# First router beside the end of the scan: its first quarter moved into the last two scan units

## The diff under test

The first router is routed quarter by quarter. Quarter 0 of the mamba output is normed, added to x, normed again, chosen and ranked inside the loop of the last two units (14 and 15), with its TensorE work as four more bank tasks of unit 15; half of quarter 1 is prepared there too. Beta is added once, at the start, into the place that the C products take later (`kept`), and the sums are stored to DRAM (`x_beta`); the late load of x reads them back, three quarters in unit 14 and one in unit 15. The last unit has 3 spread and 13 turned states in place of 8 and 8. The norm of the router goes from VectorE to ScalarE (`act_norm`, with a small `shift` on VectorE). GpSimd's indirect writes of quarters 0 and 1 are put between its other work. `dve_stats`, `pool_rstd` and `pool_put` are as before; `choose(0)` and `place(0)` wait for the bank tasks.

```diff
 SPREAD = (0, 2, 4, 7, 8, 9, 13, 15)
 
+SPREAD_OF = {UNITS - 1: (3, 8, 13)}
+
 
 def is_turned(s):
-    return s % STATE not in SPREAD and s >= AHEAD
+    return s % STATE not in SPREAD_OF.get(s // STATE, SPREAD) and s >= AHEAD
...
+    if u == UNITS - 1:
+
+        tasks += [(("tok", 0, 0), [10]), (("tok", 1, 0), [10]), (("log", 0, 0), [11]), (("cnt", 0, 0), [13])]
     return tasks
...
@@ -443,19 +478,33 @@
                     out=dispatched[f], out_offset=bass.IndirectOffsetOnAxis(ap=put_at[:, j:j + 1], axis=0),
                     in_=rows_out[:, j, :], in_offset=None).then_inc(sem(f"e{f}_put"), 16)
 
+        def pool_gamma(pool, q):
+            pool.wait_ge(sem("n1_out"), q + 1)
+            nc.gpsimd.tensor_tensor(yo[:, tiles_of(q), :], yo[:, tiles_of(q), :],
+                                    rows[:, 0:1, :].broadcast_to([P, TQ, D]), ALU.mult).then_inc(sem("n1_gamma"), 1)
+
         def pool_route(pool):
-            for i in range(QUARTERS + 3):
-                for q in (range(2) if i == 0 else (i + 1,)):
-                    if q >= QUARTERS:
-                        continue
-                    pool.wait_ge(sem("n1_unit"), q + 1)
-                    nc.gpsimd.tensor_tensor(yo[:, tiles_of(q), :], yo[:, tiles_of(q), :],
-                                            rows[:, 0:1, :].broadcast_to([P, TQ, D]), ALU.mult).then_inc(
-                        sem("n1_gamma"), 1)
-                if i < QUARTERS:
-                    pool_rstd(pool, "e0", i, 1)
-                if 0 <= i - 3:
-                    pool_put(pool, 0, range(TQ * (i - 3), TQ * (i - 2)))
+            def puts(q, k):
+                pool_put(pool, 0, range(TQ * q + 2 * k, TQ * q + 2 * k + 2))
+
+            pool_gamma(pool, 1)
+            puts(0, 0)
+            pool_rstd(pool, "e0", 1, 1)
+            pool_rstd(pool, "n1", 2, 0)
+            puts(0, 1)
+            puts(0, 2)
+            pool_gamma(pool, 2)
+            pool_rstd(pool, "n1", 3, 0)
+            puts(0, 3)
+            pool_rstd(pool, "e0", 2, 1)
+            pool_gamma(pool, 3)
+            for k in range(4):
+                puts(1, k)
+                if k == 0:
+                    pool_rstd(pool, "e0", 3, 1)
+            for q in (2, 3):
+                for k in range(4):
+                    puts(q, k)
             pool_own(pool)
...
+            for j in range(TQ * q + n * part, TQ * q + n * part + n):
+                last = nc.scalar.activation(tokn[:, j, :], src[:, j, :], ACT.Identity,
+                                            scale=rstd[:, which, j:j + 1], bias=shift[:, which, j:j + 1])
+            if part == parts - 1:
+                last.then_inc(sem(f"{name}_out"), 1)
 
         def act_route(act):
-            for i in range(QUARTERS + 2):
-                for q in (range(2) if i == 0 else (i + 1,)):
-                    if q >= QUARTERS:
-                        continue
-
-                    act.wait_ge(sem("n1_shift"), q + 1)
-                    for j in range(TQ * q, TQ * q + TQ):
-                        last = nc.scalar.activation(yo[:, j, :], yo[:, j, :], ACT.Identity,
-                                                    scale=rstd[:, 0, j:j + 1], bias=shift[:, 0, j:j + 1])
-                    last.then_inc(sem("n1_unit"), 1)
-                if 0 <= i - 1 < QUARTERS:
-                    for g in (2 * i - 2, 2 * i - 1):
-                        act_tokens(act, 0, g)
-                if 0 <= i - 2:
-                    act_probs(act, 0, i - 2)
+
+            act_norm(act, "e0", x, 1, 1, 0)
+            act_norm(act, "n1", yo, 2, 0, 0)
+            act_tokens(act, 0, 2)
+            act_tokens(act, 0, 3)
+            act_norm(act, "n1", yo, 3, 0, 0)
+            act_norm(act, "e0", x, 2, 1, 0)
+            act_probs(act, 0, 1)
+            act_tokens(act, 0, 4)
+            act_tokens(act, 0, 5)
+            act_norm(act, "e0", x, 3, 1, 0)
+            act_probs(act, 0, 2)
+            act_tokens(act, 0, 6)
+            act_tokens(act, 0, 7)
+            act_probs(act, 0, 3)
 
         def act_experts(act, f):
...
@@ -531,21 +587,18 @@
 
             return choose, place
 
-        def dve_route(dve, link):
-            choose, place = dve_router(dve, link, 0)
-            for i in range(QUARTERS + 3):
-                if i < QUARTERS:
-                    dve.wait_ge(sem("n1_gamma"), i + 1)
-                    dve.wait_ge(sem("x_beta"), QUARTERS)
-                    link(nc.vector.tensor_tensor(x[:, tiles_of(i), :], x[:, tiles_of(i), :],
-                                                 yo[:, tiles_of(i), :], ALU.add))
-                    dve_stats(dve, link, "e0", x, i)
-                if 0 <= i - 1 < QUARTERS:
-                    dve_apply(dve, "e0", x, tokn, i - 1, 1)
-                if 0 <= i - 2 < QUARTERS:
-                    choose(i - 2)
-                if 0 <= i - 3:
-                    place(i - 3)
+        def dve_route_in(dve, link, q):
+
+            dve.wait_ge(sem("n1_gamma"), q + 1)
+            dve.wait_ge(sem(f"x_in{q}"), 32)
+            link(nc.vector.tensor_tensor(x[:, tiles_of(q), :], x[:, tiles_of(q), :], yo[:, tiles_of(q), :], ALU.add))
+            dve_stats(dve, link, "e0", x, q)
+
+        def dve_shift_of(dve, name, q, which):
+            dve.wait_ge(sem(f"{name}_rstd"), q + 1)
+            nc.vector.scalar_tensor_tensor(out=shift[:, which, tiles_of(q)], in0=mv[:, tiles_of(q), 0], scalar=-1.0,
+                                           in1=rstd[:, which, tiles_of(q)], op0=ALU.mult, op1=ALU.mult).then_inc(
+                sem(f"{name}_shift"), 1)
 
         def dve_experts(dve, link, f):
...
@@ -975,11 +1055,17 @@
                     sp.dma_start(dst, src).then_inc(sem("slots_empty"), 16)
                 if k == 10 and u + 1 < UNITS:
                     sp_c_row(sp, u + 1)
-                if u == UNITS - 1 and k in (8, 10, 12, 14):
-                    q = k // 2 - 4
+
+                if u == UNITS - 2 and k >= 13:
+                    q = (2, 3, 0)[k - 13]
+                    if q == 2:
+                        sp.wait_ge(sem("m_scan"), STATE * u + 8)
                     if q == 0:
-                        sp.wait_ge(sem("m_scan"), STATE * u)
-                    sp.dma_start(x[:, TQ * q:TQ * q + TQ, :], x_dram[q]).then_inc(sem(f"x_in{q}"), 16)
+                        sp.wait_ge(sem("m_dA"), STATE * (u + 1))
+                    sp.dma_start(x[:, tiles_of(q), :], x_beta[q]).then_inc(sem(f"x_in{q}"), 16)
+                if u == UNITS - 1 and k == 6:
+                    sp.wait_ge(sem("m_scan"), STATE * u)
+                    sp.dma_start(x[:, tiles_of(1), :], x_beta[1]).then_inc(sem("x_in1"), 16)
 
             sp.wait_ge(sem("m_ysum"), NSTEP)
...
             nc.gpsimd.memset(slots[:], 0.0).then_inc(sem("rows_zero"), 1)
-            for q in range(QUARTERS):
-                pool_rstd(pool, "n0", q, 0)
             def add_beta(q):
 
-                pool.wait_ge(sem(f"x_in{q}"), 32)
-                xq = x[:, TQ * q:TQ * q + TQ, :]
-                nc.gpsimd.tensor_tensor(xq, xq, rows[:, 1:2, :].broadcast_to([P, TQ, D]), ALU.add).then_inc(
-                    sem("x_beta"), 1)
-
+                pool.wait_ge(sem(f"x_in{q}"), 16)
+                nc.gpsimd.tensor_tensor(kept(q), x[:, tiles_of(q), :], rows[:, 1:2, :].broadcast_to([P, TQ, D]),
+                                        ALU.add).then_inc(sem("x_beta"), 1)
+
+            pool_rstd(pool, "n0", 0, 0)
+            pool_rstd(pool, "n0", 1, 0)
+            pool.wait_ge(sem("rows_in"), 16)
+            add_beta(0)
+            pool_rstd(pool, "n0", 2, 0)
+            pool_rstd(pool, "n0", 3, 0)
...
@@ -1024,6 +1117,8 @@
                     pool.wait_ge(sem(f"m_c{s % C_RING}"), 16 * (s // C_RING + 1))
                     if s >= RING:
                         pool.wait_ge(sem("m_ysum"), s - RING + 1)
+                    if s == 0:
+                        pool.wait_ge(sem("x_kept"), 16 * QUARTERS)
                     nc.gpsimd.tensor_tensor(
                         halves_of(hC[:, s % RING]), halves_of(hs[:, s % RING]),
                         Cs[:, s % C_RING, :].rearrange("p (h t) -> p h t", h=1).broadcast_to([P, HALVES, UT]),
@@ -1034,17 +1129,16 @@
                         pool_dt(pool, u + 1)
                     if u + 1 < UNITS and k == 7:
                         pool_du(pool, u + 1)
-                    if u == UNITS - 1 and k in (8, 12):
-                        add_beta((k - 8) // 4)
-            for q in (2, 3):
-                add_beta(q)
-
-
-            nc.gpsimd.tensor_copy(rows_out[:, :, D], route[:, EXPERTS + TILES:EXPERTS + 2 * TILES]).then_inc(
-                sem("own_rows"), 1)
+                    if u == UNITS - 2 and k == 10:
+                        pool_rstd(pool, "n1", 0, 0)
+                    if u == UNITS - 2 and k == 15:
+                        pool_gamma(pool, 0)
+                    if u == UNITS - 1 and k == 2:
+                        pool_rstd(pool, "e0", 0, 1)
```

(132 more changed lines are left out.)

74 lines of the change are left out of this document (51 added, 23 removed).

## The computation

```python
x = L0_attn_a_x
x = x + attn_a(_layernorm(x))   # two mamba directions: yo = yf + flip(yb); ln_gamma*(yo-mu)/sqrt(var+eps) + ln_beta
x = x + ffn(_layernorm(x))      # mixture of experts, below
x = x + attn_b(_layernorm(x))
x = x + ffn(_layernorm(x))

# attn_a, the recurrence, 16 states for each of 256 inner channels
h = dA_t * h + dBu_t
y = einsum('bdn,bn->bd', h, C_t)

# ffn
tokens = layer_norm(inputs)
logits = tokens @ gate_weight.T
probs, top1 = softmax(logits), argmax(logits)
onehot = one_hot(top1, 8)
rank_e = cumsum(onehot, axis=0) - onehot      # how many earlier tokens chose the same expert
rank = sum(rank_e * onehot, -1)
keep = rank < CAPACITY
dispatch = zeros((8, CAPACITY, 128)).at[top1, slot].add(tokens * keep[:, None])
h = gelu(einsum('ech,ehi->eci', dispatch, wi))
expert_out = einsum('eci,eih->ech', h, wo)
out = residual + weight[:, None] * expert_out[top1, slot]
```

## Where the time went without the edit

| what | before |
|---|---|
| time, median of 3 | 1234.08 us |
| the profiled execution's own time, and its span | 1232.7 us, 1230.7 us |
| busy: PE, DVE, ACT, POOL | 953.8, 1021.2, 895.1, 947.6 us |
| last scan step starts | 802.09 us |
| first and last indirect write of the first router start | 857.76 us, 897.13 us |
| rows read back from DRAM start | 900.41 us |
| granted clock of TensorE, 830 to 890 us, as a share of the full one | 0.50 |

### One profiled run, no edit

The page is one execution under the profiler, slowest core; times in us unless marked ns, Lnnn a source line. Parts: engine busy times, 40 slices in busy tenths (PEclk is TensorE's granted clock), DMA queues, the critical chain, the costliest instruction groups (busy, mean ns, idle before and its releaser), DMA issues.

```text
span 1230.7 us, 17148 instructions
## 1 busy us (share of the span) xinstructions
PE 953.8 (78%) x5961; PEld 723.4 (59%) x5961; DVE 1021.2 (83%) x1350; ACT 895.1 (73%) x1620; POOL 947.6 (77%) x541
## 2 busy tenths in 40 slices
PE   5789999999999999999999977735264568887281
PEld 2366776776776776766766766635264235666281
DVE  6499999999999999999999999989233899874241
ACT  2699999999999999999999997632032566564130
POOL 3299999999999999999999998874754354345543
PEclk9799999999999999999999989875577679999586
DMA  5224424325333223323323333431113000000115
GB/s 160 70 70 139 122 87 134 116 94 131 111 96 101 90 84 98 93 82 103 87 88 96 88 91 89 137 123 47 53 59 92 1 0 1 1 9 27 35 55 151
DMA packets 76565, 101.91 MB, mean 83 GB/s; under 512 B 7256, under 2 KB 40920, under 8 KB 76096
## 3 DMA queue, kind: packets, MB, share of 16 engines
q1 hardware_dynamic: 73408, 94.46, 26.0%
q0 software_dynamic: 3072, 6.36, 1.5%
HBM read 85.49 MB, written 15.30 MB: 82 GB/s over the span
## 4 chain that ended last, share of the span: by engine, by line
DVE 36%; issue 23%; PE 22%; POOL 8%; ACT 7%; DMA 2%; POOLq 0%; DVEq 0%; SPq 0%; ACTq 0%
DVE r L1383 17%; DVE PS L1377 7%; PE PS L675 3%; PE PS L696 3%; PE PS L732 3%; POOL dispatched L442 2%; PE PS L432 2%; ACT work L874 2%; PE PS L421 2%; POOL wi L1027 2%; ACT wo L858 2%; DVE work L1475 2%; PE PS L771 1%; ACT rows_out L606 1%; PE PS L373 1%
## 5 line engine op out<-in xcount | busy, mean ns | idle before, releaser
L1027 POOL TENSOR_TENSOR wi<-r,work 128x1024 f32<-128x1024 f32 x256 | 600.6, 2363 | 49.8 <-DVE r L1383 49.7
L1383 DVE TENSOR_TENSOR_SCAN r<-wo,PS 128x1024 f32<-128x1024 f32 x256 | 573.3, 2276 | 6.1 <-PE PS L675 1.5
L696 PEld LDWEIGHTS PS<-ident,wi 128*128 128x128 f32 x2048 | 234.2, 141 | 84.6 <-issue 65.8
L696 PE MATMUL PS<-ident,wi 128*128 128x128 f32 x2048 | 270.2, 275 | 4.4 <-POOL wi L1027 2.7
L874 ACT ACTIVATE work<-work,bT 128x256 f32<-128x256 f32 x508 | 215.3, 496 | 0.2
L858 ACT ACTIVATE wo<-work,acols 128x510 f32<-128x510 f32 x256 | 169.2, 712 | 8.0 <-DVE r L1383 5.6
L858 ACT ACTIVATE wo<-x,acols 128x510 f32<-128x510 f32 x256 | 167.6, 710 | 1.6 <-DVE x L1362 1.3
L675 PE MATMUL PS<-ident,work 128*128 128x128 f32 x1016 | 139.0, 281 | 37.4 <-DVE r L1383 36.7
L675 PEld LDWEIGHTS PS<-ident,work 128*128 128x128 f32 x1016 | 114.1, 143 | 55.1 <-DVE r L1383 54.5
L732 PE MATMUL PS<-xT,w_misc 128*128 128x512 f32 x256 | 125.7, 608 | 1.9 <-ACT xT L649 1.7
L1377 DVE TENSOR_TENSOR PS<-x,PS 128x1024 f32<-128x1024 f32 x65 | 78.8, 1212 | 12.5 <-PE PS L680 11.7
(11 more groups left out here) (190 smaller groups left out, 1733.5 us busy)
## 6 DMA issues: line engine op xcount, KB each, us to landing
work<-c_rows SPq DMA_DIRECT2D x256, 256.0 KB, 3.2
x<-x_in SPq DMA_DIRECT2D x8, 512.0 KB, 5.9
combined<-slots SPq DMA_DIRECT2D x4, 1024.0 KB, 6.1
r<-combined SPq DMA_DIRECT2D x8, 512.0 KB, 6.2
dispatched<-slots SPq DMA_DIRECT2D x2, 1040.0 KB, 7.2
work<-dispatched SPq DMA_DIRECT2D x8, 260.0 KB, 3.7
wi<-wi_in SPq DMA_DIRECT2D x1, 2048.0 KB, 8.1
wo<-wo_in SPq DMA_DIRECT2D x1, 2048.0 KB, 12.5
```

The source lines that it names most:

```text
L696: last = nc.tensor.matmul(y4[:, i, h, :], hC[:, s % RING, UT * h + P * i:UT * h + P * i + P], ident[:], start=(n == 0 and i % 2 == 0 and h ...
L1027: nc.gpsimd.tensor_tensor(halves_of(hC[:, s % RING]), halves_of(hs[:, s % RING]), Cs[:, s % C_RING, :].rearrange("p (h t) -> p h t", h=1). ...
L1383: nc.vector.tensor_tensor_scan(hs[:, s % RING, way], dA[:, s % RING, way], flat(X[s % 2])[:, way], 0.0, ALU.mult, ALU.add).then_inc(sem("m ...
```

## On the chip

Change in run time: -0.76%.

The kernel takes 1224.18 us after the change (median of 4 runs, 1223.73 to 1225.55) against 1234.41 us before: a ratio of 0.9924, 95% interval 0.9908 to 0.994. The profiled execution has a span of 1223.5 us against 1230.7 us. That is 7.2 us less, where the medians differ by 10.2 us: the times of one kernel spread by 2 us and more (1223.73 to 1225.55 us here), and a row of one trace can't be read finer than that.

What follows compares the result with a forecast made beforehand. After the scan, VectorE and router hand-offs, then GpSimd's 32 writes, were taken as the bound. Scan end near 813 us plus 70 us puts the last write near 883 us against 898 us: -15 us, about 1219 us, range 1209 to 1229 us.

Steps and rivals of the forecast that it cites:

- That the scan would end near 813 us: End of the last scan step: 804.4 us before, plus 13 us of VectorE work and 1 to 2 us of bubbles, less 6 us.
- The VectorE work moved into it: Last scan units: adds, statistics, choice and rank of quarter 0 and statistics of quarter 1, 13 us more of VectorE, not hidden.
- 1 to 2 us of bubbles: Last scan units: 1 to 2 us added to the scan's end on top of the moved VectorE work.
- The turned states: Last scan unit: five multiplications for spread states fewer on VectorE, 1.21 us each, 6 us off the scan's end.
- The betas at the start: Start of the kernel: the additions fit into GpSimd's idle 6.28 us ahead of the first split, costing 0 to 1 us.
- From the scan's end to the last write: GpSimd behind the scan: quarter 1's writes after about 38 us, then 24 writes and one rstd in 32 us; 70 us.
- That the moved work pays: Routing work moved ahead of the scan's end: last write near 883 us against 898 us, though the scan ends later.
- Later stages unchanged: Behind the last write: experts and later stages stay as they are.

## Review

### Why the prediction was right in direction and range, and where it missed

The kernel went from 1234.4 to 1224.2 us; forecast was 1219 us, between 1209 and 1229 us. (The scan has 16 units, 0 to 15, of 16 steps; behind it the tokens go through the router in four quarters, each written out by GpSimd with 8 of 32 indirect writes.) The last of these writes moved forward by 9.2 us. Its parts, by kernels that were each changed one step further; the ratio is that of the kernel's time to the time before, with its 95% interval:

| kernel | last write starts, us | step | ratio of times |
|---|---|---|---|
| before | 897.13 | | |
| + 13 turned states in the last unit | 894.09 | -3.0 | 0.9971 (0.9954 to 0.9988) |
| + new order of quarters and writes, router's norm on ScalarE | 891.83 | -2.3 | 0.9967 (0.9941 to 0.9992) |
| + beta added at the start, not in and behind the last unit | 886.59 | -5.2 | 0.9932 (0.9913 to 0.9951) |
| + quarter 0 routed inside the last two scan units: the full change | 887.90 | +1.3 | 0.9924 (0.9908 to 0.994) |

The write times are of one execution each. The times bear out the first step and the third (5.6 us between the medians of ten runs each with beta late and early, the latter with the router's norm on VectorE); the second and the fourth are too small for them.

**The main cause of the gain** is that work left the engines that were the bound where the scan ends. The larger part is GpSimd's: it lost four additions of beta (2.35 us each), two of which stood right behind its last product, as in this row of the kernel before:

```profile
807.12 4.67 POOL L1012 TENSOR_TENSOR x<-x,rows 128x1024 f32<-128x1024 f32 x2
```

Moving them to the start is worth 5.2 us at the last write. With beta added late again, and quarter 0 behind the scan, the kernel took 1230.9 us, and the first rstd behind the scan (one over the standard deviation, which every norm waits for) started at 807.14 us, when the two additions were done; with beta early it took 1225.1 us, and that rstd started at 801.36 us. The other part is VectorE's: five multiplications less in the last unit, alone in the kernel before, brought 3.0 us. The overlap for which the change was mostly made brought nothing: with it 1224.2 us, without it 1225.1 us (their ratios lie within each other's intervals), and by the last write 1.3 us lost. The parts were taken in this order only: the overlap together with late beta was not run, so what the additions would cost there is open. Nor was the new order of quarters and writes run alone; with the router's norm back on VectorE, and quarter 0 behind the scan, the time stayed at 1225.3 us, so no share of that norm can be seen.

**That the scan would end near 813 us** was the step that failed: it ended at 820.1 us. The VectorE work moved into it was sized right. Forecast were 13 us more; with that work taken out again the scan ended 21.7 us earlier, and the added rows, from their start to the next scan step, sum to 21.4 us (3.1 and 2.0 us in unit 14; 5.9, 0.9, 4.1, 1.1, 0.1 and 4.1 us in unit 15). Of these, 9.1 us are rows longer than the same row elsewhere in the trace: the add 3.37 us for 1.23, two shifts 2.03 and 1.02 us for 0.16, two variance rows 0.78 and 1.82 us for 0.17, a comparison 2.15 us for 0.17. That leaves 12.3 us of work. The term "1 to 2 us of bubbles" was the one mis-sized: it is 9.1 us, and no hand-off but VectorE waiting for GpSimd's product to end. For one of those rows this is shown by experiment: with its operands in PSUM it took 0.17 us in place of 2.15 us. For the others it rests on the trace: the shifts and variance rows end within 0.1 us of the end of a GpSimd product, and the add about 1.1 us behind one.

**The turned states** (five more steps of the last unit whose input needs no multiplication on VectorE), forecast at 6 us: alone they moved the scan's end by 6.6 us, so the size was right, but the last write by 3.0 us only, since GpSimd then bounded the end of the scan. Taken out of the full change they cost 3.2 us at both places.

**The betas at the start**, forecast to cost 0 to 1 us since GpSimd stood idle for 6.28 us: the first scan step came 1.5 us later, and with beta late again the scan ended 2.2 us earlier. Four additions are 9.4 us, more than that idle time, and GpSimd's first split started 2.15 us later. But the step was delayed by VectorE, whose norm of two quarters went from 4.19 to 13.24 us beside the additions and the splits. That they would free GpSimd at the other end by more had no term in the sum; this missing term is the largest gain of the change.

**From the scan's end to the last write**, forecast at 70 us with quarter 1's first write after about 38 us: 67.8 us and 37.0 us measured, and 24 writes and one rstd took 30.9 us against 32 us forecast. The order of GpSimd, followed row by row, was right. What the forecast did not ask is where these two would stand without the overlap: 88.2 us and 57.5 us behind a scan end that is 21.7 us earlier, thus at nearly the same time. So the path of the changed kernel was followed well, but for the 7 us of the scan's end, and that is why the time fell in the range. That the moved work pays, which the forecast took for granted, did not hold. The direction came true by the five multiplications, for which it had a term, and by the additions of beta, for which it had none; in that it was lucky.

**Later stages unchanged**: from the last write to the end of the span 333.6 us before and 335.6 us after. The 2.0 us stay open: 335.6 us too with the turned states alone in the kernel before, and 334.8 us in the full change without them.

### What to carry to other kernels

When work is moved under a loop, price it beside what the other engines run there: a VectorE add of 1.23 us cost 3.37 us beside GpSimd's products (and 2.95 us behind the loop beside another GpSimd row), and an 8-column comparison 2.15 us for 0.17 us. Here VectorE was busy 58.0 of 60 us in the loop and GpSimd 56.3, and the moved work came back in full; in such a place look first for work that can leave these engines (here four additions and five multiplications). And when a change has several parts, run it with the headline part undone: here that kernel was within 1 us of the full one.

### What the hardware showed that was not expected

A VectorE operation on 8 columns whose operands all lay in SBUF took up to 2.40 us beside GpSimd's 2.35 us products, and the comparison among them kept to 0.17 us when its input was in PSUM. Statistics rows (one input in SBUF) took 1.64 us for eight either way, and the scan and the spread multiplication, which each have an operand in PSUM, kept their 2.29 and 1.21 us throughout. The lengthening was sometimes missing where it could stand: a sum over 64 columns (TENSOR_REDUCE), SBUF to SBUF, took 0.21 us in the middle of a GpSimd product (at 813.42 us, in the kernel with that comparison's input in PSUM), and in the full change the choice of quarter 0 ran at 0.22 us a row beside a GpSimd rstd on 8 columns (807.11 to 808.74 us); what that operation holds, and when, stays open.
